# A two-layer graph network on one core: joining two scalar message parts before they are summed

## The chip, the cores and the metric

The kernel runs on one core of a Trainium2 chip. The metric is device time in microseconds (us), from the start of the program to its end; three timed runs of the kernel before gave 4056.61, 4063.45 and 4063.86 us. The engines are named as in the profile: PE (TensorE matmuls), PEld (its weight loads), DVE (VectorE), ACT (ScalarE), POOL (GpSimd), SP (SyncE, which here only starts DMAs).

## The reference, cut to what matters

Two layers run over the same graph: 6250 nodes, 206250 edges sorted by receiving node. The first layer (a weighted sum of neighbours) isn't touched by the change. The second layer computes, for each edge, a message of one scalar part `m0e` (64 channels) and a vector part `m1e` (64 channels x 3), sums them by receiving node, and multiplies the sums by small matrices:

```python
r = silu(silu(silu(edge_rbf @ M1) @ M2) @ M3)
tpw = (r @ M4).reshape(-1, 4, C)                 # C = 64
x0, x1 = up0[snd], up1[snd]                      # rows gathered by sender
sh0, sh1 = edge_sh[:, 0], edge_sh[:, 1:]
m0e = tpw[:, 0] * x0 * sh0 + tpw[:, 3] * sum_x(x1 * sh1) * inv3
m1e = tpw[:, 1] * x0 * sh1 + tpw[:, 2] * x1 * sh0
msg0 = segment_sum(m0e, rcv)
msg1 = segment_sum(m1e, rcv)
A0 = msg0 @ W_lin0
A1 = msg1 @ W_lin1                               # for each of the 3 components
...                                              # products of A0 and A1, matrices, normalisation
```

The scalar message has two parts, one with `tpw[:, 0]` and one with `tpw[:, 3]`. In the kernel before both are summed over edges separately and meet only in the matmul with `W_lin0`.

## The kernel before, in words

After a first stage that normalises the input (to about 56 us of the span), the first layer's edge loop runs to about 1705 us, a stage between the layers to about 1815 us, and the second layer's edge loop to 3869 us. The rest is the read-out stage (lines 1660 to 1772), the last matrices, and the normalisation of the output.

The second layer's edge loop takes the edges in 202 units of 1024. A unit `s` (even or odd) has two batches `j` of 512 edges, and a batch has `G` = 4 groups of 128 edges, one edge a partition. For each batch:

- POOL issues four indirect DMAs (line 1136), each of which gathers 128 rows of 256 floats from the table `up_tab` into `rows_g`. Before a batch it waits until the products that read the same slot of `rows_g` one unit-pair earlier are done (`prods`).
- ACT waits for the four gathers (`got`) and writes `x1s`: 12 activations of 128x64 (line 1419), the three vector components times `sh1`.
- PE makes the radial weights `tpw` in PSUM (line 1434).
- DVE runs `products`: `y = x1s0 + x1s1` (line 1483), `t0, t1 = tpw * x0` (1487), `y += x1s2` (1489), three vector products (1490), and `tpw3 * y` (1492). The six 64-wide blocks a group stand in `prod`.
- PE runs `sums` (lines 1447, 1449, 1450): for each group three matmuls, whose stationary operands are pairs of blocks (128 columns) of `prod`, and whose moving operands are one-hot matrices that hold `sh` already: 128 columns (`sh1` and plain), then 32 and 32 (`sh0`).
- DVE adds the window of 32 nodes into the accumulator `acc` (lines 1502, 1503, 1505).

Within a unit the order of DVE is written out by hand in `unit`: the products of batch 0, the window of the unit before's batch 1, the comparison for the next unit's one-hot matrix (`eq`, line 1163), the products of batch 1, the one-hot times `sh` for the next unit (`hot`, line 1169, two instructions of 128x512), and the window of batch 0. In that order PE does the radial weights of the next batch ahead of the sums of this one. All engines keep this order; semaphores (`got`, `scaled`, `t_ready`, `prods`, `summed`, `added`) tie them together.

In the read-out stage PE multiplies `acc` by `lin_sb`, 320 nodes at a time and two slots `s` in turn (line 1668): 10 matmuls a slot, each of which the trace shows as two passes. ACT and DVE then form the products of `A0` and `A1` for that slot (lines 1709 to 1772), and the slot is free when line 1772 has ended.

The constants are loaded by POOL at the very start (`wts2`, line 287).

## Time and profile before

| | |
|---|---|
| median of three timed runs | 4063.45 us |
| profiled execution, its own time | 4058.82 us |
| its span, first to last instruction | 4056.7 us |
| PE busy | 3675.2 us, 91% |
| PEld busy | 2848.1 us, 70% |
| DVE busy | 2899.7 us, 71% |
| POOL busy | 2809.9 us, 69% |
| ACT busy | 2102.0 us, 52% |
| mean granted TensorE clock | 0.979 |

Busy shares are means over the whole span, and an instruction that is issued back to back may leave fixed gaps that don't count as busy. So the share alone doesn't tell which engine sets the pace of the edge loop; for that one reads, for each engine, what ended its idle time.

### The profile page before, as it was taken

The page shows a single profiled execution, that of the slowest core. Times are in us where ns is not written, and L with a number is a line of the kernel's source. Part 1 is how long each engine was busy: PE and PEld are TensorE (multiplying, and loading weights), DVE is VectorE, ACT ScalarE, POOL GpSimd, SP SyncE. Part 2 cuts the span into 40 slices and gives each one's busy share as a digit, 9 for nine tenths or more (in the row PEclk, how much of TensorE's full clock was granted, in tenths as well). Part 3 has the DMA queues.
Part 4 walks back from the last instruction along what each step waited for, and adds up shares of the span by engine and source line. Part 5 has one row for each costly group of instructions (what it writes and reads, how often), then busy time and mean ns, then how long its engine had stood idle before and what let it go on. Part 6 is the DMA issues. An engine that isn't in the chain of part 4 may idle for free. (4 is left out here: it accounts for less than half of the span.)

```text
span 4056.7 us, 87619 instructions
## 1 busy us (share of the span) xinstructions
PE 3675.2 (91%) x23420; PEld 2848.1 (70%) x23420; DVE 2899.7 (71%) x7504; ACT 2102.0 (52%) x6864; POOL 2809.9 (69%) x2936
## 2 busy tenths in 40 slices
PE   4999999999999999889999999999999999999974
PEld 3878877877877887776666666666666666666654
DVE  7675575576566567367888888888888888888866
ACT  5454354354345345265555555555555555555532
POOL 6777777777777777617777777777777777777702
PEclk9999999999999999999999999999999999999987
DMA  7555555555455555474555555555555455555423
GB/s 224 156 166 151 147 166 150 146 165 155 143 164 157 148 153 162 129 267 130 133 133 132 133 133 134 133 132 133 133 133 132 132 133 132 134 134 132 129 80 115
DMA packets 491309, 587.92 MB, mean 145 GB/s; under 512 B 247997, under 2 KB 345905, under 8 KB 490306
## 3 DMA queue, kind: packets, MB, share of 16 engines
q0 software_dynamic: 139312, 378.46, 34.5%
q1 hardware_dynamic: 314714, 146.43, 12.8%
q10 hardware_dynamic: 37020, 59.89, 4.1%
q8 instruction: 119, 1.95, 0.2%
q14 instruction: 144, 1.18, 0.1%
HBM read 492.38 MB, written 92.12 MB: 144 GB/s over the span
## 5 line engine op out<-in xcount | busy, mean ns | idle before, releaser
L1136 POOL DMA_INDIRECT work<-up_tab,work x1616 | 1540.0, 953 | 496.3 <-issue 454.6
L1419 ACT ACTIVATE work<-work 128x64 f32<-128x64 f32 x4848 | 1201.3, 334 | 835.7 <-DMA work<-up_tab,work 835.7
L598 POOL DMA_INDIRECT acc<-h_tab,rec_sb x1264 | 1196.8, 947 | 476.4 <-issue 414.0
L1447 PE MATMUL ps<-mlp,work 128*128 128x128 f32 x3232 | 763.5, 318 | 147.0 <-DVE work L1492 137.5
L1447 PEld LDWEIGHTS ps<-mlp,work 128*128 128x128 f32 x3232 | 494.4, 192 | 472.4 <-issue 297.4
L1434 PE MATMUL ps<-m_diag,work 128*128 128x512 f32 x1616 | 809.8, 625 | 9.4 <-DMA work<-r_tab 9.4
L783 PEld LDWEIGHTS ps<-work,acc 128*128 128x128 f32 x5056 | 634.2, 192 | 152.2 <-issue 128.0
L783 PE MATMUL ps<-work,acc 128*128 128x128 f32 x5056 | 650.6, 276 | 13.6 <-DVE work L909 13.6
L1450 PE MATMUL ps<-mlp,work 128*128 128x32 f32 x3232 | 630.3, 277 | 0.0
L1449 PE MATMUL ps<-mlp,work 128*128 128x32 f32 x3232 | 498.2, 236 | 0.0
L1450 PEld LDWEIGHTS ps<-mlp,work 128*128 128x128 f32 x3232 | 494.0, 193 | 0.0
L1449 PEld LDWEIGHTS ps<-mlp,work 128*128 128x128 f32 x3232 | 493.3, 193 | 0.0
L635 ACT ACTIVATE edge_sb<-edge_sb 128x128 bf16<-128x128 bf16 x1059 | 347.1, 393 | 196.1 <-DVE edge_sb L931 178.9
L909 DVE TENSOR_SCALAR work<-ps,edge_sb,rec_sb 128x128 f32<-128x128 f32 x1264 | 427.5, 402 | 7.9 <-DVE work L966 1.7
L1434 PEld LDWEIGHTS ps<-m_diag,work 128*128 128x128 f32 x1616 | 282.4, 195 | 209.1 <-issue 199.5
L1490 DVE TENSOR_TENSOR work<-ps,work 128x768 f32<-128x768 f32 x404 | 383.8, 950 | 0.0
L1483 DVE TENSOR_TENSOR work<-work 128x256 f32<-128x256 f32 x404 | 171.8, 425 | 292.3 <-ACT work L1419 285.6
L942 DVE TENSOR_TENSOR acc<-acc,ps 128x343 f32 x352 | 181.3, 515 | 160.7 <-PE ps L793 154.0
L923 DVE TENSOR_TENSOR acc<-acc,ps 128x256 f32 x158 | 66.5, 421 | 310.8 <-PE ps L783 237.8
L1487 DVE TENSOR_TENSOR work<-ps,work 128x512 f32<-128x512 f32 x404 | 275.9, 683 | 0.2 <-PE ps L1434 0.2
L643 ACT ACTIVATE mlp<-ps 128x512 f32<-128x512 f32 x201 | 119.9, 597 | 278.9 <-PE ps L753 278.9
L1169 DVE TENSOR_TENSOR mlp<-mlp,work 128x512 f32<-128x512 f32 x404 | 259.7, 683 | 0.0
(235 smaller groups left out, 4272.5 us busy)
## 6 DMA issues: line engine op xcount, KB each, us to landing
r_tab<-acc ACTq DMA_DIRECT2D x202, 256.0 KB
work<-r_tab SPq DMA_DIRECT2D x202, 256.0 KB
work<-up_tab,work POOLq DMA_INDIRECT x1616
acc<-h_tab,rec_sb POOLq DMA_INDIRECT x1264
mlp<-in_edge_attr SPq DMA_DIRECT2D x199, 64.0 KB
h_tab<-work SPq DMA_DIRECT2D x10, 640.0 KB, 7.6
work<-x_tab SPq DMA_DIRECT2D x1, 6400.0 KB, 21.2
x_tab<-mlp ACTq DMA_DIRECT2D x48, 128.0 KB
```

What stands on the lines that cost most here:

```text
L598: pool.indirect_dma_start(out=rows_1[:, s, q, :], out_offset=None, in_=h_tab, in_offset=bass.IndirectOffsetOnAxis(ap=rec_i[:, i, q:q + 1], ...
L635: last = nc.scalar.activation(hot_lo[:, c % 2, w, :], hot_lo[:, c % 2, 3, :], ACT.Copy, scale=cols[:, 2 + w, c % GC:c % GC + 1])
L783: mm = nc.tensor.matmul(sums_ps[s][:, half * WU:(half + 1) * WU], rows_1[:, s, q, half * P:(half + 1) * P], hot_u[:, s, q, :], start=(q == ...
L909: last = nc.vector.tensor_scalar(hot_u[:, s, q, :], ps[:, IOTA, 0:WU], rel_1[:, q:q + 1], rec_1[:, r, 16 + q:17 + q], ALU.is_equal, ALU.mult)
L1136: pool.indirect_dma_start(out=rows_g[:, s, q, :], out_offset=None, in_=table, in_offset=bass.IndirectOffsetOnAxis(ap=idx[:, s, q:q + 1], a ...
L1419: last = nc.scalar.activation(x1s[:, j, v, g, :], rows_g[:, s, q, (v + 1) * C:(v + 2) * C], ACT.Copy, scale=sh[:, s, a:a + 1])
L1434: mm = nc.tensor.matmul(ps[:, 2 * j + two, :], r3[:, s, (2 * j + two) * P:(2 * j + two + 1) * P], m4_diag[:, :, :].rearrange("p h d -> p ( ...
L1447: nc.tensor.matmul(bank[:, 0:4 * W], pair[:, 2, :], hot[:, 1:5, :].rearrange("p a w -> p (a w)"), start=(g == 0), stop=False)
L1449: nc.tensor.matmul(bank[:, 4 * W:5 * W], pair[:, 0, :], hot[:, 0, :], start=False, stop=False)
L1450: mm = nc.tensor.matmul(bank[:, 5 * W:6 * W], pair[:, 1, :], hot[:, 0, :], start=False, stop=(g == G - 1))
L1487: nc.vector.tensor_tensor(to[:, :, 0:6:5, :], t[:, :, 0:2, :], bc(up[:, :, 0, :], 2, 2), ALU.mult)
L1490: nc.vector.tensor_tensor(to[:, :, 1:4, :], bc(t[:, :, 3, :], 2, 3), up[:, :, 1:4, :], ALU.mult)
```

## The change

The scalar message is now made whole on DVE. ACT writes a further block for each group: `x0 * sh0` into a fifth 64-wide block that the rows of `rows_g` now have (the gathers fill the first 256 floats of 320 as before). DVE multiplies `tpw` with `x0` and with `x0 * sh0` in one instruction, multiplies `tpw3 * y` into block 0, and adds block 0 to block 5, an instruction more; that add now ends `products`. The blocks are then five, not six: the sums take them as 128, 64 and 128 columns, the halves of the accumulator are swapped, and the windows are added in other slices. In the read-out stage 8 matmuls a slot stand where 10 stood. Four small constant loads more are issued at the start.

On DVE, `products` and the `hot` step behind it of one batch 1 (names are the tiles written and read, `work` holds `x1s`, `y`, `rows_g` and `prod`, `ps` is PSUM, `mlp` the one-hot matrices). Before:

```order
L1483 TENSOR_TENSOR work<-work 128x256
L1487 TENSOR_TENSOR work<-ps,work 128x4x2x64
L1488 REGISTER_ALU
L1489 TENSOR_TENSOR work<-work 128x256
L1490 TENSOR_TENSOR work<-ps,work 128x4x192
L1492 TENSOR_TENSOR work<-ps,work 128x4x64
L1169 TENSOR_TENSOR mlp<-mlp,work 128x4x128 x2
```

The same place of the changed kernel, where the lines have moved by four or one:

```order
L1487 TENSOR_TENSOR work<-work 128x256
L1491 TENSOR_TENSOR work<-ps,work 128x4x128
L1492 REGISTER_ALU
L1493 TENSOR_TENSOR work<-work 128x256
L1495 TENSOR_TENSOR work<-ps,work 128x4x64
L1496 TENSOR_TENSOR work<-ps,work 128x4x192
L1499 TENSOR_TENSOR work<-work 128x4x64
L1170 TENSOR_TENSOR mlp<-mlp,work 128x4x128 x2
```

The product with `y` has moved ahead of the vector products, right behind the instruction that writes `y`; the add L1499 is new, and `hot` stands behind it.

On ACT, the loop's instructions of three batches before (with the semaphores that each waits for):

```order
L1419 ACTIVATE work<-work 128x64 [waits y_ready1,got3_01]
L1419 ACTIVATE work<-work 128x64 x11
L1414 REGISTER_ALU [waits got3_10,edge3_1]
L1419 ACTIVATE work<-work 128x64 [waits y_ready0]
L1419 ACTIVATE work<-work 128x64 x11
L1419 ACTIVATE work<-work 128x64 [waits y_ready1,got3_11]
L1419 ACTIVATE work<-work 128x64 x11
```

And one batch of the changed kernel, up to the next batch's wait:

```order
L1421 ACTIVATE work<-work 128x64 [waits y_ready1,got3_01]
L1421 ACTIVATE work<-work 128x64 x2
L1423 ACTIVATE work<-work 128x64
L1421 ACTIVATE work<-work 128x64 x3
L1423 ACTIVATE work<-work 128x64
L1421 ACTIVATE work<-work 128x64 x3
L1423 ACTIVATE work<-work 128x64
L1421 ACTIVATE work<-work 128x64 x3
L1423 ACTIVATE work<-work 128x64
L1416 REGISTER_ALU [waits got3_10,edge3_1]
```

A batch has 16 activations of the same shape where it had 12, and the signal to DVE comes behind the sixteenth.

The diff:

```diff
@@ -204,11 +204,12 @@
         for lo in range(2):
             r = slice(lo * C, (lo + 1) * C)
             wts += [(m2_sb[r, r], m2), (m3_sb[r, r], m3)]
-            wts2 += [(m4_sb[r, 0:2, :], m4v[:, 0:2, :]), (m4_sb[r, 2, :], m4v[:, 3, :]), (m4_sb[r, 3, :], m4v[:, 2, :])]
+            wts2 += [(m4_sb[r, b, :], m4v[:, (1, 0, 3, 2)[b], :]) for b in range(4)]
             wts2 += [(up_sb[r, 0, r], (w_up0, w_up1)[lo]), (up_sb[r, 1, r], w_up1),
                      (sc_sb[r, 0, r], (w_sc0, w_sc1)[lo]), (sc_sb[r, 1, r], w_sc1),
                      (wb_sb[r, 0, r], w_b0), (wb_sb[r, 1, r], w_b1),
-                     (lin_sb[0:C, 0, lo, r], w_lin0), (lin_sb[C:P, 1, lo, r], w_lin1), (lin_sb[0:C, 2, lo, r], w_lin1),
+                     (lin_sb[C:P, 0, lo, r], w_lin0), (lin_sb[0:C, 1, lo, r], w_lin1),
+                     (lin_sb[0:C, 2, lo, r], w_lin1), (lin_sb[C:P, 2, lo, r], w_lin1),
                      (wc_sb[r, 0:5], wc0), (wc_sb[r, 5:9], wc1)]
         for i, v in enumerate((gamma0, beta0, gamma1)):
             wts2.append((gb_sb[:, i, :], v.unsqueeze(0).to_broadcast([P, C])))
@@ -424,10 +425,10 @@
 
 
 
-        rows_g = work[:, 0:2 * 8 * D].rearrange("p (s k d) -> p s k d", s=2, k=8)
-        prod = work[:, 4096:7168].rearrange("p (j k b c) -> p j k b c", j=2, k=G, b=6)
-        x1s = work[:, 7168:8704].rearrange("p (j v g c) -> p j v g c", j=2, v=3, g=G)
-        y = work[:, 8704:8960].rearrange("p (g c) -> p g c", g=G)
+        rows_g = work[:, 0:2 * 8 * 5 * C].rearrange("p (s k d) -> p s k d", s=2, k=8)
+        prod = work[:, 5120:8192].rearrange("p (j k b c) -> p j k b c", j=2, k=G, b=6)
+        x1s = work[:, 8192:9728].rearrange("p (j v g c) -> p j v g c", j=2, v=3, g=G)
+        y = work[:, 9728:9984].rearrange("p (g c) -> p g c", g=G)
         onehot = mlp[:, :].rearrange("p (s k a w) -> p s k a w", s=2, k=8, a=5)
         rel = work[:, 10496:10504]
         idx = work[:, 10504:10520].bitcast(I32).rearrange("p (s k) -> p s k", s=2)
@@ -1134,7 +1135,7 @@
                             for g in range(G):
                                 q = j * G + g
                                 pool.indirect_dma_start(
-                                    out=rows_g[:, s, q, :], out_offset=None, in_=table,
+                                    out=rows_g[:, s, q, 0:D], out_offset=None, in_=table,
                                     in_offset=bass.IndirectOffsetOnAxis(ap=idx[:, s, q:q + 1], axis=0),
                                 ).then_inc(S["got"][s][j], 16)
 
@@ -1384,6 +1385,7 @@
         prods = [[sem(f"prods{s}{j}") for j in range(2)] for s in range(2)]
         scaled = [[sem(f"scaled{s}{j}") for j in range(2)] for s in range(2)]
         y_part = sem("y_part")
+        part_one, part_two = sem("part_one"), sem("part_two")
         y_ready = [sem(f"y_ready{j}") for j in range(2)]
         add_one = sem("add_below")
         acc2_zero = sem("acc2_zero")
@@ -1416,8 +1418,10 @@
                                     q = j * G + g
                                     for v in range(3):
                                         a = 4 * q + v + 1
-                                        last = nc.scalar.activation(x1s[:, j, v, g, :], rows_g[:, s, q, (v + 1) * C:(v + 2) * C],
-                                                                    ACT.Copy, scale=sh[:, s, a:a + 1])
+                                        nc.scalar.activation(x1s[:, j, v, g, :], rows_g[:, s, q, (v + 1) * C:(v + 2) * C],
+                                                             ACT.Copy, scale=sh[:, s, a:a + 1])
+                                    last = nc.scalar.activation(rows_g[:, s, q, D:D + C], rows_g[:, s, q, 0:C],
+                                                                ACT.Copy, scale=sh[:, s, 4 * q:4 * q + 1])
                                 last.then_inc(scaled[s][j], 1)
                     act.sem_inc(S3["settled"], 1)
 
@@ -1446,7 +1450,7 @@
                         pair = prod[:, j, g, :, :].rearrange("p (b two) c -> p b (two c)", two=2)
                         nc.tensor.matmul(bank[:, 0:4 * W], pair[:, 2, :], hot[:, 1:5, :].rearrange("p a w -> p (a w)"),
                                          start=(g == 0), stop=False)
-                        nc.tensor.matmul(bank[:, 4 * W:5 * W], pair[:, 0, :], hot[:, 0, :], start=False, stop=False)
+                        nc.tensor.matmul(bank[0:C, 4 * W:5 * W], prod[:, j, g, 1, :], hot[:, 0, :], start=False, stop=False)
                         mm = nc.tensor.matmul(bank[:, 5 * W:6 * W], pair[:, 1, :], hot[:, 0, :], start=False, stop=(g == G - 1))
                     mm.then_inc(S3["summed"][s][j], 1)
 
@@ -1476,7 +1480,7 @@
                     def products(s, j, k, use, gu):
 
                         t = ps[:, 2 * j:2 * j + 2, :].rearrange("p a (g b c) -> p (a g) b c", g=2, b=4)
-                        up = rows_g[:, s, j * G:(j + 1) * G, :].rearrange("p g (b c) -> p g b c", b=4)
+                        up = rows_g[:, s, j * G:(j + 1) * G, :].rearrange("p g (b c) -> p g b c", b=5)
                         to = prod[:, j, :, :, :]
                         dve.wait_ge(scaled[s][j], use + 1)
                         dve.wait_ge(prods[(s + 1 - j) % 2][1 - j], use + (s if j == 0 else 1))
@@ -1484,12 +1488,15 @@
                         dve.wait_ge(t_ready[s][j], use + 1)
                         dve.wait_ge(S3["got"][s][j], k * (16 * G) + 16 * G)
                         dve.wait_ge(S3["summed"][1 - s][j], use + s)
-                        nc.vector.tensor_tensor(to[:, :, 0:6:5, :], t[:, :, 0:2, :], bc(up[:, :, 0, :], 2, 2), ALU.mult)
+                        nc.vector.tensor_tensor(to[:, :, 4:6, :], t[:, :, 0:2, :], up[:, :, 0:5:4, :], ALU.mult).then_inc(part_one, 1)
                         dve.wait_ge(y_part, gu * 2 + (j + 1))
                         nc.vector.tensor_tensor(y, y, x1s[:, j, 2], ALU.add).then_inc(y_ready[j], 1)
+                        dve.wait_ge(y_ready[j], gu + 1)
+                        nc.vector.tensor_tensor(to[:, :, 0, :], t[:, :, 2, :], y, ALU.mult).then_inc(part_two, 1)
                         nc.vector.tensor_tensor(to[:, :, 1:4, :], bc(t[:, :, 3, :], 2, 3), up[:, :, 1:4, :], ALU.mult)
-                        dve.wait_ge(y_ready[j], gu + 1)
-                        nc.vector.tensor_tensor(to[:, :, 4, :], t[:, :, 2, :], y, ALU.mult).then_inc(prods[s][j], 1)
+                        dve.wait_ge(part_one, gu * 2 + (j + 1))
+                        dve.wait_ge(part_two, gu * 2 + (j + 1))
+                        nc.vector.tensor_tensor(to[:, :, 5, :], to[:, :, 5, :], to[:, :, 0, :], ALU.add).then_inc(prods[s][j], 1)
 
                     def add_window(u, use, gu, s, j):
 
@@ -1498,11 +1505,12 @@
 
                         dve.wait_ge(S3["added"][1 - j], gu + j)
                         sums = ps[:, 6 + j, 0:6 * W].rearrange("p (q w) -> p q w", q=6)
-                        below, m0, both = acc[C:P, 0:3, ds(b, W)], acc[0:C, 0, ds(b, W)], acc[:, 0:3:2, ds(b, W)]
-                        nc.vector.tensor_tensor(below, below, sums[C:P, 0:3, :], ALU.add).then_inc(add_one, 1)
-                        nc.vector.tensor_tensor(m0, m0, sums[0:C, 3, :], ALU.add).then_inc(add_one, 1)
+                        vectors, more = acc[0:C, 0:3, ds(b, W)], acc[0:C, 0:2, ds(b, W)]
+                        below = acc[C:P, 0:3:2, ds(b, W)]
+                        nc.vector.tensor_tensor(vectors, vectors, sums[0:C, 0:3, :], ALU.add).then_inc(add_one, 1)
+                        nc.vector.tensor_tensor(below, below, sums[C:P, 3:6:2, :], ALU.add).then_inc(add_one, 1)
                         dve.wait_ge(add_one, gu * 4 + (2 * j + 2))
-                        nc.vector.tensor_tensor(both, both, sums[:, 4:6, :], ALU.add).then_inc(S3["added"][j], 1)
+                        nc.vector.tensor_tensor(more, more, sums[0:C, 4:6, :], ALU.add).then_inc(S3["added"][j], 1)
 
                     def unit(k, s, first=False, last=False):
 
@@ -1662,7 +1670,7 @@
                         n = (k * 2 + s) * BN
                         pe.wait_ge(u_el[s], k * 9)
 
-                        for q, parts in enumerate((((0, 0),), ((0, 1),), ((1, 1), (2, 2)), ((2, 1),))):
+                        for q, parts in enumerate((((0, 0),), ((0, 1),), ((1, 1),), ((2, 2),))):
                             for h in range(2):
                                 for b, wl in parts:
                                     mm = nc.tensor.matmul(ps[:, 4 * s + q, 0:BN], lin_sb[:, wl, h, :], acc[:, b, ds(n + h * HN, BN)],
```

## Rows read from the trace of the kernel before

**Rows 1.** The page's first part: busy time of each engine, share, instructions.

```profile
PE 3675.2 (91%) x23420; PEld 2848.1 (70%) x23420; DVE 2899.7 (71%) x7504; ACT 2102.0 (52%) x6864; POOL 2809.9 (69%) x2936
```

**Rows 2.** Waits of POOL, 1850 to 3850 us: total us, times, longest.

```profile
POOL work L1136 <- issue: 447.5, 1469, 0.3
```

**Rows 3.** The page's costliest groups: busy us, mean ns, then idle before.

```profile
L1136 POOL DMA_INDIRECT work<-up_tab,work x1616 | 1540.0, 953 | 496.3 <-issue 454.6
...
L598 POOL DMA_INDIRECT acc<-h_tab,rec_sb x1264 | 1196.8, 947 | 476.4 <-issue 414.0
```

**Rows 4.** Timeline of POOL: start us, us, instruction; gathers of one unit.

```profile
2512.64 0.95 POOL L1136 DMA_INDIRECT work<-up_tab,work  x1 [0.30 <-issue]
2513.89 1.02 POOL L1136 DMA_INDIRECT work<-up_tab,work  x1 [0.30 <-issue]
```

**Rows 5.** Timeline of ACT and DVE, the batch 1 of that unit.

```profile
2507.94 2.97 ACT L1419 ACTIVATE work<-work 128x64 f32<-128x64 f32 x12 [1.88 <-DMA work<-up_tab,work]
...
2510.94 0.42 DVE L1483 TENSOR_TENSOR work<-work 128x256 f32<-128x256 f32 x1 [1.17 <-ACT work L1419]
2511.28 0.68 DVE L1487 TENSOR_TENSOR work<-ps,work 128x512 f32<-128x512 f32 x1
2511.88 0.42 DVE L1489 TENSOR_TENSOR work<-work 128x256 f32<-128x256 f32 x1
2512.22 0.95 DVE L1490 TENSOR_TENSOR work<-ps,work 128x768 f32<-128x768 f32 x1
2513.08 0.42 DVE L1492 TENSOR_TENSOR work<-ps,work 128x256 f32<-128x256 f32 x1
2513.41 1.28 DVE L1169 TENSOR_TENSOR mlp<-mlp,work 128x512 f32<-128x512 f32 x2
...
2515.02 0.18 DVE L1503 TENSOR_TENSOR acc<-acc,ps 64x32 f32 x1
2515.24 0.22 DVE L1505 TENSOR_TENSOR acc<-acc,ps 128x64 f32 x1
```

**Rows 6.** Timeline of the loop's first units: POOL and DVE.

```profile
1831.63 0.42 DVE L1483 TENSOR_TENSOR work<-work 128x256 f32<-128x256 f32 x1 [5.35 <-ACT work L1419]
1831.73 1.14 POOL L1136 DMA_INDIRECT work<-up_tab,work  x1 [0.30 <-issue]
...
1838.72 1.28 DVE L1169 TENSOR_TENSOR mlp<-mlp,work 128x512 f32<-128x512 f32 x2
...
1839.42 1.41 POOL L1136 DMA_INDIRECT work<-up_tab,work  x1 [0.30 <-issue]
```

**Rows 7.** Groups by shape, 1850 to 3850 us: busy, mean ns, idle before.

```profile
L1419 ACT ACTIVATE work<-work 128x64 f32<-128x64 f32 x4774 | 1182.9, 334 | 815.7 <-DMA work<-up_tab,work 815.7
...
L1169 DVE TENSOR_TENSOR mlp<-mlp,work 128x512 f32<-128x512 f32 x398 | 255.9, 683 | 0.0
L1483 DVE TENSOR_TENSOR work<-work 128x256 f32<-128x256 f32 x398 | 169.3, 425 | 278.6 <-ACT work L1419 271.8
L1489 DVE TENSOR_TENSOR work<-work 128x256 f32<-128x256 f32 x398 | 165.2, 415 | 0.0
```

**Rows 8.** Timeline of PE at the sums of a batch 0.

```profile
2508.77 0.48 PE L1447 MATMUL ps<-mlp,work 128*128 128x128 f32 x2 [0.63 <-DVE work L1492]
```

**Rows 9.** The chain that ended last, the read-out stage: start us, us, what.

```profile
3870.59 8.17 PE ps L1668 x20
...
3884.90 5.66 PE ps L1668 x20
...
3903.17 7.24 PE ps L1668 x20
```

**Rows 10.** Timeline of POOL and DVE in the read-out stage.

```profile
3891.43 6.93 POOL L1654 TENSOR_TENSOR work<-work,gb_sb 128x3200 f32<-128x3200 f32 x1 [37.85 <-DMA work<-x_tab]
3891.64 7.07 DVE L1752 TENSOR_TENSOR mlp<-mlp 128x320 f32<-128x320 f32 x1 [1.53 <-ACT mlp L1709]
```

**Rows 11.** Timeline of POOL at the start of the program.

```profile
59.66 1.03 POOL L598 DMA_INDIRECT acc<-h_tab,rec_sb  x1 [27.86 <-issue]
```

## The prediction

> **What bounds the kernel now.** I read the page's busy shares first: PE is the busiest engine with 91% [rows 1], and a reader would guess that lighter matmuls make the kernel faster. Then I read, for the second edge loop, what ended each engine's idle time. PE's idle time there ends with DVE's last product of a batch [rows 8], ACT's with the landing of a gather, DVE's with ACT [rows 5, 7]. POOL alone waits for nobody: its idle pieces end by "issue", 0.3 us at most [rows 2]. So POOL sets the pace, though it is only 69% busy over the span: 1616 gathers with 1540.0 us busy and 496.3 us of fixed gaps make 2036 us [rows 3], which is the loop. A gather and its gap are 0.95 + 0.30 = 1.25 us, a unit has eight: 10.0 us, and all others follow in step.
>
> The third view, the timeline, shows the one thing that stretches a gather. The gather at 1839.42 took 1.41 instead of 0.95 us; DVE's two `hot` instructions (L1169, both operands in SBUF) ran from 1838.72 to 1840.00, and the gather ended 0.83 after them [rows 6]. The one at 1831.73 took 1.14; L1483 (also SBUF with SBUF) ended at 1832.05, and the gather 0.82 after it [rows 6]. Both fit one reading: 0.12 us after its start a gather needs something that such a DVE instruction holds, waits to that instruction's end, and then has 0.83 left. A DVE instruction with a PSUM operand doesn't hold it: at 2512.64 + 0.12 = 2512.76 L1490 is running, and that gather takes 0.95 [rows 4, 5]. In the steady unit the point falls at 2513.89 + 0.12 = 2514.01, inside the first `hot` instruction, which ends at 2513.41 + 0.68 = 2514.09 [rows 4, 5, 7]: 0.08 to wait, and the gather takes 1.02. So before, the loop loses little: the mean gather of this loop is 953 ns, that of the first layer, 947 [rows 3], a difference of 10 us in 1616, or 0.05 a unit.
>
> **The change part by part.** *Where `hot` moves to.* DVE's work on a batch 1 starts when ACT ends, and ACT starts when that batch's fourth gather has landed, so `hot` hangs on POOL's clock by a fixed chain, and what matters is by how much the chain grows, against 1.25. ACT: 12 activations take 2.97, one 0.334 [rows 5, 7], so each further one costs (2.97 - 0.33) / 11 = 0.24; four cost 0.96. DVE: from L1483 to L1492, behind which `hot` starts 0.33 later, it was 2513.08 - 2510.94 = 2.14 [rows 5]. Now it is 0.34 to the 512-wide product, 0.60 to the second half of `y`, then the product with `y`, which must wait for `y` to be written. L1503 and L1505 show such a dependence: 0.22 from start to start, 0.18 of it the first one [rows 5], so 0.04 behind the end; 0.42 + 0.04 = 0.46. Then 0.34 to the vector products (as L1489 to L1490) and 0.86 to the new add (as L1490 to L1492) [rows 5]: 2.60, or 0.46 more. Together `hot` starts 0.96 + 0.46 = 1.42 later after the same gather.
>
> *What that costs.* 1.42 is one gather (1.25) and 0.17. In the unit above `hot` would run from 2513.41 + 1.42 = 2514.83, its first instruction to 2515.51. The gather at 2513.89 passes freely, the next starts at 2515.14 and reaches its point at 2515.26: it waits 0.25, where 0.08 was waited before. That is 0.17 a unit, and 202 units make **+34 us**. The gather that is held is the one on whose landing the next `hot` hangs, so the delay moves both alike and doesn't cure itself. The other instructions with two SBUF operands miss the points: L1483's successor runs 2511.90 to 2512.32 (points at 2511.51 and 2512.76), the second half of `y` 2512.84 to 2513.26 (next point 2514.01), the new add 2514.50 to 2514.92 (next 2515.26). The nearest miss is that of `y`, by 0.08.
>
> From both sides: without the dependence stall the step is 0.34 (L1489 to L1490 [rows 5]), `hot` moves by 1.30, and the loop grows by 0.05 x 202 = 10. The moved loads of `r_tab` and the edge data, which follow ACT's signal 0.96 later, may shift a landing by some 0.15, of which the trace shows nothing: 0.32 x 202 = 65. I take 0.17, since each of its pieces is a row of the same shape.
>
> The Trainium skill's page "SBUF — State Buffer", sections "SBUF: two separate sides" and "Who interferes with whom", has a rule for this: a VectorE instruction with two SBUF inputs contends with a GpSimd instruction that reads SBUF, and the one that begins first keeps the shared ports for its whole length. The first half is what the stretched gathers show [rows 6]. By the second half a gather that runs would also stop DVE, and the new add, begun inside a gather (0.95 of every 1.25 us), would be stretched to that gather's end. Against it: L1483 and L1489 keep means of 425 and 415 ns [rows 7] in a loop where gathers run three quarters of the time, and L1752 with 7.07 us beside POOL's L1654 [rows 10] shows what a true hold looks like.
>
> *What hides elsewhere.* PE: the 64-column stationary operand costs at most what 128 columns do and at least nothing; PE waits for DVE's last product by 0.63 [rows 8], so either only changes how long it waits. DVE's own load: 0.34 for the add, 0.12 for the stall, 0.04 for a wider window add (L1505 against L1503 [rows 5]), twice a unit: 1.0 of the 1.4 that it idles a unit ahead of L1483 (278.6 in 199 units [rows 7]), so DVE stays under POOL's 10.0; without that cover each 0.1 would cost 20 us. ACT: 2 x 3.93 = 7.9 of 10.0. The slots of `rows_g` come free 1.4 later; POOL's waits show nothing but issue [rows 2], and a slot is filled again two units (20 us) after. The four loads more at the start stand ahead of 27.86 us that POOL idles [rows 11].
>
> *The read-out stage.* A slot has 16 passes instead of 20. The chain runs through six such PE pieces, of which the first three took 8.17, 5.66 and 7.24 [rows 9]; a fifth off each is 1.6 + 1.1 + 1.4, and 1.1 for each of the others, 7.4 at most. POOL's L1654 starts when a load lands and holds DVE for 7 us [rows 10], and DVE's products for two slots fill most of a turn, so I take **-6** (0 to -7.4). The last unit drains 1.4 later and its sums are shorter: **+1**.
>
> Sum, against the profiled execution: 4058.8 + 34 - 6 + 1 = **4088 us**. The median of the runs lies 4.6 above that execution; this is left to the range. With the ends: 4058.8 + 10 - 7.4 + 1 = 4062, and 4058.8 + 65 - 6 + 1 = 4119.
>
> **The rivals.** (a) *The second hold.* If the chain is 0.1 shorter or longer than reckoned, another instruction catches a point: `y`, up to 0.4 a unit, or the add in batches 0 when DVE comes late. At +0.45 a unit the loop grows by 91: 4145. For it: `y` misses by 0.08 only. Against: its pieces are measured rows.
> (b) *The points are missed.* If `hot` moves by 1.17 or a little less, the point falls at the end of its first instruction, as nearly as before, and the loop stays: 4058.8 - 6 + 1 = 4054; with every stretch gone, 10 less, 4044. For it: before, it sits within 0.08 of that end. Against: four activations and one add can hardly cost 0.25 less than their rows.
> (c) *PE is the bound after all*, as its 91% suggests. Then 64-column loads would pay; but gathers without any stretch still take 1616 x 1.25 = 2020, so 4040 is the floor. Against it: POOL waits for nothing but issue, and PE for DVE [rows 2, 8]. By the Trainium skill's page "TensorE: Matmul & The Clock Gate", section "LDWEIGHTS (loading the stationary operand)", the time of a weight load goes with its columns, so half of them would take half the time; no row here has a 64-column load.
> (d) *The lighter PE loses its clock.* At 1.2 instead of 2.4 GHz the work that fills 91% of PE's time [rows 1] would take about 1.8 times a unit, some 8 us more; held for a tenth of the units, 160 us: 4214. Against: PE would then be busy throughout, and only its waits for DVE [rows 8] grow.
> (e) *Gathers stop DVE* for whole instructions: half a gather for each new add is 2 x 0.5 a unit on a DVE with 0.4 to spare, 0.6 x 202 = 121: 4175. This is the second half of the Trainium skill's rule named above.
>
> **How the numbers follow.** Forecast 0.75; (a) 0.09; (b) 0.10; (c) 0.02; (d) 0.02; (e) 0.02. A measurement of this kernel can tell about 0.2%, here 8 us. Slower by more: the forecast but for its low end (0.69), (a), (d), (e), 0.82 in all; the same: the low end and half of (b), 0.11; faster: the rest, 0.07. The forecast's own range is 4062 to 4119; the nearer half of (b), at 4054, is taken in, so the range is 4053 to 4119, and it leaves out (a), the rest of (b), (c), (d) and (e), 0.2 in all.
>
> **What would show it.** In the changed profile the mean gather of the loop should rise from 953 to about 974 ns (34 us in 1616), with one gather in eight at about 1.15 to 1.2, each beginning inside the first `hot` instruction; POOL should still wait for issue alone. PE's idle time ahead of the sums should grow, and the PE pieces of the read-out stage be a fifth shorter. If POOL waits for products, or the gathers keep 953 ns, I am wrong.

## The result, and the profile after

The changed kernel takes **4243.39 us** (median of four executions, 4242.19 to 4252.01) where the kernel before takes 4061.4 (4056.61 to 4063.86): 1.0457 times as long, 95% interval 1.0445 to 1.0469. The forecast was 4088, its range ended at 4119. Its sign came out right, but by luck: the loss comes from PE, which the forecast had put at nothing. What was missed is 155 us. The ratios of the experiments below are each taken against runs of the kernel before that stood beside them (medians 4060.8 to 4065.2 us).

The first part of the page of the changed kernel, busy time and the granted clock over 40 slices; it answers to [rows 1]:

```profile
span 4241.1 us, 89967 instructions
...
PE 3996.4 (94%) x23380; PEld 2971.3 (70%) x23380; DVE 3072.3 (72%) x7908; ACT 2487.8 (59%) x8480; POOL 2881.1 (68%) x2940
...
PEclk9999999999999999989999999999999999999987
```

PE has 40 instructions fewer and narrower loads, and is busy 321 us longer. The next view cuts two stretches of 900 us out of the second edge loop: length, then busy time of PE, PEld, DVE, ACT and POOL, then the granted clock. First the kernel before, then the changed one:

```profile
2000.00:2900.00 900.00, 838.27 (x5015) 604.96 (x5013) 732.47 (x1793) 532.60 (x2150) 681.85 (x717) 0.99 0.51 133
```

```profile
2000.00:2900.00 900.00, 900.00 (x4574) 606.35 (x4572) 737.50 (x1796) 641.47 (x2613) 652.99 (x657) 0.95 0.45 121
2900.00:3800.00 900.00, 900.00 (x4604) 608.40 (x4604) 742.30 (x1808) 645.62 (x2630) 652.78 (x657) 0.95 0.45 122
```

PE no longer waits at all, and it gets through 9% fewer matmuls (4574 for 5015) in the same time. PE is the bound of this loop now. The waits say the same (1900 to 3800 us: who waits for whom, total us, times, longest):

```profile
POOL work L1137 <- issue: 467.8, 1332, 2.1
ACT work L1421 <- DVE work L1493: 424.2, 258, 3.2
...
DVE work L1491 <- PE ps L1438: 136.7, 202, 1.9
DVE acc L1510 <- PE ps L1454: 122.0, 173, 1.0
...
POOL work L1137 <- DVE work L1499: 54.0, 53, 2.3
```

POOL, whose idle pieces before were 0.3 us at most [rows 2], waits up to 2.3 us for products, and up to 2.1 us where the profile names no cause ("issue"); DVE waits for PE's matmuls, ACT for DVE. Everyone is late behind PE.

**Where PE's time comes from.** A group of edges has three matmuls, L1451, L1453 and L1454 (L1447, L1449 and L1450 before). The timeline of PE at full clock (start us, us), one group and the start of the next, before:

```profile
2509.46 0.47 PE L1447 MATMUL ps<-mlp,work 128*128 128x128 f32 x2
2509.76 0.31 PE L1449 MATMUL ps<-mlp,work 128*128 128x32 f32 x2
2509.91 0.39 PE L1450 MATMUL ps<-mlp,work 128*128 128x32 f32 x2
2510.13 0.47 PE L1447 MATMUL ps<-mlp,work 128*128 128x128 f32 x2
```

and after:

```profile
2500.64 0.47 PE L1451 MATMUL ps<-mlp,work 128*128 128x128 f32 x2
2501.03 0.30 PE L1453 MATMUL ps<-mlp,work 128*64 128x32 f32 x2
2501.27 0.41 PE L1454 MATMUL ps<-mlp,work 128*128 128x32 f32 x2
2501.51 0.47 PE L1451 MATMUL ps<-mlp,work 128*128 128x128 f32 x2
```

From one L1447 to the next it was 0.67 us, from one L1451 to the next it is 0.87. The narrow matmul itself is no longer than the wide one (0.30 for 0.31), but it starts 0.39 behind its forerunner where it was 0.30, and the wide one after it 0.24 behind it where it was 0.15. The weight loads (PEld) of the changed kernel show where the time goes. A row stands for two loads, as each of these matmuls is made in two passes:

```profile
2500.61 0.30 PEld L1451 LDWEIGHTS ps<-mlp,work 128*128 128x128 f32 x2
2501.03 0.19 PEld L1453 LDWEIGHTS ps<-mlp,work 128*64 128x64 f32 x2
2501.26 0.30 PEld L1454 LDWEIGHTS ps<-mlp,work 128*128 128x128 f32 x2
2501.48 0.30 PEld L1451 LDWEIGHTS ps<-mlp,work 128*128 128x128 f32 x2
```

The load of 64 columns is shorter (0.19 for 0.30), as a reader would hope, but its row starts 0.42 behind the row ahead of it; in the trace of before the same three rows start at 2509.43, 2509.65 and 2509.88, 0.22 apart. Pass by pass (medians, 1900 to 3800 us): in the kernel before, the load of L1449 starts 0.002 us after the last pass of L1447 has begun; in the changed kernel the narrow load of L1453 starts 0.203 after the last pass of L1451 has begun, and the wide load behind it 0.151 after the last narrow pass has. The Trainium skill's page "TensorEngine Tiling (Array Packing)", section "Key Properties", has a rule: changing the tiling mode drains the TensorE. The rows agree with it as far as they go, if a 64-column operand counts as another mode, which is a reading: a wait stands at each change of width.

Four groups make 0.8 us a batch. Back to back, PE needs 5.21 us for a batch now, and so some 4.40 before (four times 0.20 less); POOL's four gathers allow 5.04 (2030 us in 403 intervals from batch to batch). The narrow loads carried PE past POOL.

**And the clock.** The start of each batch's radial matmuls (L1438) in one piece of the changed kernel:

```profile
2449.59 1.96 PE L1438 MATMUL ps<-m_diag,work 128*128 128x512 f32 x4
2454.80 3.48 PE L1438 MATMUL ps<-m_diag,work 128*128 128x512 f32 x4
2461.70 3.55 PE L1438 MATMUL ps<-m_diag,work 128*128 128x512 f32 x4
2468.61 1.92 PE L1438 MATMUL ps<-m_diag,work 128*128 128x512 f32 x2
```

At the full level (2.4 GHz) they take 1.96 us and the batch 5.21 (2449.59 to 2454.80). Where the granted clock falls to 1.2 GHz under them they take 3.5 and the batch 6.9. The granted clock (the number ahead of the last two) over the first batch and over the second one's radial matmuls:

```profile
2449.59:2454.80 5.21, 5.21 (x30) 3.61 (x30) 4.41 (x12) 3.85 (x17) 3.99 (x5) 1.00 0.40 103
2454.80:2458.28 3.48, 3.48 (x7) 1.50 (x7) 1.41 (x5) 2.18 (x10) 2.56 (x4) 0.54 0.34 100
```

That happens in 68 of the 403 intervals, mostly in strings of two to four batches; before, in 10. The sum over the intervals: 335 with a mean of 5.24 and 68 with 6.85, where all had a mean of 5.04: 335 x 0.20 + 68 x 1.81 = 67 + 123 = 190 us. The read-out stage gives some 5 back, and the spans differ by 184.4.

### The profile page after: what moved, and what is told of

It is laid out like the page before. It is cut to its first block and busy times, and to the rows that moved or that the text cites. A ratio compares the mean times of both kernels' runs of the same rounds, so it can differ in the third digit from the quotient of the medians.

```text
span 4241.1 us, 89967 instructions
## 1 busy us (share of the span) xinstructions
PE 3996.4 (94%) x23380; PEld 2971.3 (70%) x23380; DVE 3072.3 (72%) x7908; ACT 2487.8 (59%) x8480; POOL 2881.1 (68%) x2940
## 5 line engine op out<-in xcount | busy, mean ns | idle before, releaser
L1137 POOL DMA_INDIRECT work<-up_tab,work x1616 | 1608.6, 995 | 609.7 <-issue 543.4
L1421 ACT ACTIVATE work<-work 128x64 f32<-128x64 f32 x4848 | 1315.1, 334 | 633.8 <-DVE work L1493 475.4
L1438 PE MATMUL ps<-m_diag,work 128*128 128x512 f32 x1616 | 904.5, 688 | 9.6 <-DMA work<-r_tab 9.6
L1451 PE MATMUL ps<-mlp,work 128*128 128x128 f32 x3232 | 729.9, 308 | 6.3 <-DVE work L1499 6.3
L1451 PEld LDWEIGHTS ps<-mlp,work 128*128 128x128 f32 x3232 | 537.8, 197 | 236.1 <-issue 236.1
L1454 PE MATMUL ps<-mlp,work 128*128 128x32 f32 x3232 | 662.0, 287 | 0.0
L1423 ACT ACTIVATE work<-work 128x64 f32<-128x64 f32 x1616 | 537.6, 333 | 0.0
L1454 PEld LDWEIGHTS ps<-mlp,work 128*128 128x128 f32 x3232 | 482.1, 188 | 65.9
L1453 PE MATMUL ps<-mlp,work 128*64 128x32 f32 x3232 | 488.7, 233 | 0.0
L1438 PEld LDWEIGHTS ps<-m_diag,work 128*128 128x128 f32 x1616 | 301.9, 207 | 240.8 <-issue 231.0
L1453 PEld LDWEIGHTS ps<-mlp,work 128*64 128x64 f32 x3232 | 309.4, 135 | 196.4 <-issue 3.5
L1491 DVE TENSOR_TENSOR work<-ps,work 128x512 f32<-128x512 f32 x404 | 278.8, 690 | 163.0 <-PE ps L1438 157.1
L629 ACT ACTIVATE acc<-ident 128x1360 f32<-128x1360 f32 (+2 forms) x56 | 78.0, 1392 | 338.9 <-PE ps L804 326.9
```

Source lines behind the costliest of these rows:

```text
L1137: pool.indirect_dma_start(out=rows_g[:, s, q, 0:D], out_offset=None, in_=table, in_offset=bass.IndirectOffsetOnAxis(ap=idx[:, s, q:q + 1], ...
L1421: nc.scalar.activation(x1s[:, j, v, g, :], rows_g[:, s, q, (v + 1) * C:(v + 2) * C], ACT.Copy, scale=sh[:, s, a:a + 1])
L1423: last = nc.scalar.activation(rows_g[:, s, q, D:D + C], rows_g[:, s, q, 0:C], ACT.Copy, scale=sh[:, s, 4 * q:4 * q + 1])
L1438: mm = nc.tensor.matmul(ps[:, 2 * j + two, :], r3[:, s, (2 * j + two) * P:(2 * j + two + 1) * P], m4_diag[:, :, :].rearrange("p h d -> p ( ...
L1451: nc.tensor.matmul(bank[:, 0:4 * W], pair[:, 2, :], hot[:, 1:5, :].rearrange("p a w -> p (a w)"), start=(g == 0), stop=False)
L1453: nc.tensor.matmul(bank[0:C, 4 * W:5 * W], prod[:, j, g, 1, :], hot[:, 0, :], start=False, stop=False)
```

## The experiments

### Is it the width of the second matmul?

The theory: the narrow second matmul makes PE's batch longer than POOL's, and without it the forecast's sum holds. Two kernels ask from both sides. *a_wide* is the changed kernel with 128 columns in that matmul again; the upper half that it sums beside is never used:

```
-  nc.tensor.matmul(bank[0:C, 4 * W:5 * W], prod[:, j, g, 1, :], hot[:, 0, :], ...
+  nc.tensor.matmul(bank[:, 4 * W:5 * W], prod[:, j, g, 1:3, :].rearrange("p b c -> p (b c)"), hot[:, 0, :], ...
```

> The changed kernel, but the matmul with 64 stationary columns takes 128 (blocks 1 and 2; the upper half of its sums is read by nobody). Theory N (the narrow matmul among wide ones is the cost): a group of sums falls from 0.87 back to 0.67 us, PE waits again, POOL sets the pace with nothing but issue ahead of its gathers, and what is left of the forecast holds: 4088 us, within 4062 to 4119, mean gather about 974 ns, one wait of about 0.25 us a unit inside the first hot instruction. Theory L (the longer ACT and DVE chain is the cost): it stays above 4200.

It took 4087.71 us, 1.006 times the kernel before (1.0043 to 1.0076). The forecast had said 4088. Theory L's 4200 is not near.

*b_narrow* is the kernel before with nothing but this matmul made narrow:

```
-  nc.tensor.matmul(bank[:, 4 * W:5 * W], pair[:, 0, :], hot[:, 0, :], ...
+  nc.tensor.matmul(bank[0:C, 4 * W:5 * W], prod[:, j, g, 0, :], hot[:, 0, :], ...
```

> The kernel before, where the second matmul of each group takes 64 stationary columns; block 1 is left out of the sums. N: groups of 0.87 us, a batch of 5.2 us on PE, PE busy throughout, the granted clock falling again and again as in the changed kernel: 4225 to 4255 us. L: no change, 4055 to 4065.

It took 4257.1 us, 1.0474 (1.0454 to 1.0494), with PE busy for 900.00 of 900 us in the loop and 5.21 us a batch. That is 2 us above the range of theory N and far from theory L's 4065. The narrow matmul alone makes the whole loss; what else the change does (the 0.6% of a_wide) adds nothing to it while PE is the bound.

### The load or the change of width?

Two orders of the same matmuls in the changed kernel. *a_grouped* makes the four narrow matmuls of a batch one after the other, so that the width changes twice a batch and not eight times:

```
-  for g in range(G): first(g); second(g); third(g)
+  first(0)
+  for g in range(G): second(g)
+  third(0)
+  for g in range(1, G): first(g); third(g)
```

> The changed kernel with the four narrow matmuls of a batch one behind the other, so that the width changes twice a batch and not eight times. N, as a cost of each change of width (0.1 us): a batch falls to 4.6 to 4.9 us on PE, POOL sets the pace, as a_wide: 4062 to 4119 us. N2, as a cost of each narrow load, whatever stands ahead of it: 4235 to 4250 as the changed kernel.

It took 4090.87 us, 1.0075 (1.0058 to 1.0092). Its timeline has all four narrow matmuls, eight passes, in one row:

```profile
2501.21 0.48 PE L1453 MATMUL ps<-mlp,work 128*128 128x128 f32 x2 [0.67 <-DVE work L1515]
2501.62 0.65 PE L1458 MATMUL ps<-mlp,work 128*64 128x32 f32 x8
2502.20 0.41 PE L1462 MATMUL ps<-mlp,work 128*128 128x32 f32 x2
```

Behind one another the narrow matmuls start 0.12 to 0.14 us apart (at 2501.62, 2501.76, 2501.88 and 2501.99); the 0.58 from the first of them to the next wide one include the wait at the way out. PE waits for DVE again (0.67). A price for each narrow load, theory N2, would have kept the time above 4235: it is the change that costs.

*a_last* puts the narrow matmul last in a group (first, third, second), but in the batch's last group, where the third must close the sums:

```
-  for g in range(G): first(g); second(g); third(g)
+  for g in range(G - 1): first(g); third(g); second(g)
+  first(G - 1); second(G - 1); third(G - 1)
```

> The changed kernel with the narrow matmul behind the 32-column matmul instead of the 128-column one, in three of four groups; as many changes of width. If a change of width costs a fixed drain: as the changed kernel, 4235 to 4250. If the narrow load only waits for the long 128-column matmul ahead of it to end: a batch of about 4.7 to 4.9 us and 4062 to 4130.

It took 4097.33 us, 1.0077 (1.0052 to 1.0102). A group, from one L1453 to the next:

```profile
2502.99 0.49 PE L1453 MATMUL ps<-mlp,work 128*128 128x128 f32 x2
2503.31 0.31 PE L1462 MATMUL ps<-mlp,work 128*128 128x32 f32 x2
2503.55 0.30 PE L1458 MATMUL ps<-mlp,work 128*64 128x32 f32 x2
2503.78 0.49 PE L1453 MATMUL ps<-mlp,work 128*128 128x128 f32 x2
```

It takes 0.79: 0.12 more than 0.67, where the order of the change costs 0.20. The first step, from the long matmul to the next, is nearly what it was (0.32 for 0.30), as no width changes there; the two steps at the changes take 0.24 and 0.23, where the second and third step before took 0.15 and 0.22. The time lies in the range of the second theory (the narrow load only waits for the long matmul), but the passes speak against it: the narrow load starts 0.204 us after the last pass ahead of it has begun, behind a 32-column matmul here as behind the 128-column one (0.203) in the changed kernel, and the wide load behind it 0.151 in both. The wait at a change is the same in both orders; in this one a narrow matmul stands where the slower third step stood, and that gives 0.08 of the 0.20 back. A batch has 4.97 us, just under POOL's pace, so most of the loss is gone though PE is nearly always busy (887.62 of 900 us). A price that was only a little smaller cost little: this kernel takes 0.8% more than the kernel before, a_wide 0.6%.

### Why is the clock lost?

Three kernels were to tell whether the half-clock batches come from the changes of width or from a PE that never waits. *w_split* is a_wide with the first matmul made as two of 64 moving columns: a fourth load in each group, all of 128 columns.

```
-  matmul(bank[:, 0:4 * W], pair[:, 2, :], hot[:, 1:5, :] ...
+  matmul(bank[:, 0:2 * W], pair[:, 2, :], hot[:, 1:3, :] ...
+  matmul(bank[:, 2 * W:4 * W], pair[:, 2, :], hot[:, 3:5, :] ...
```

> The kernel with the wide second matmul, in which the first matmul of a group (128 moving columns) is made as two of 64 with the same 128-column stationary operand: four weight loads of 128 columns in a group instead of three, no change of width anywhere. If every pass is set by its weight load (0.112 us a pass, two passes for each), a group takes 4 x 0.224 = 0.90 us on PE instead of 0.67, and a batch 1.72 + 4 x 0.90 = 5.3 us, longer than POOL's 5.03. Theory P (all that the narrow matmul did was to make PE's batch longer than POOL's, and the half-clock radial passes came from PE that never rests at such a period): the same picture without any narrow load, PE busy throughout, 50 to 80 batches with half-clock radial passes, 4240 to 4310 us. Rival C (the half-clock batches come from the changes of width): PE sets the pace at full clock, 1830 + 404 x 5.3 + 203 = 4160 to 4190 us, with some 10 half-clock batches. If a pass costs less than its load and the batch stays under 5.0 us, 4085 to 4100, which would tell neither.

Its four executions took 4259, 6149, 6153 and 6155 us. Of the profiled one (6153 us, span 6150.8 us) a window of the loop:

```profile
2500.00:2700.00 200.00, 200.00 (x700) 158.68 (x699) 88.31 (x215) 74.62 (x304) 77.00 (x79) 0.50 0.25 65
```

In this execution PE is busy throughout at the lower level, 1.2 GHz, in the whole loop, and a batch takes 10.24 us. The 4259 us lie in theory P's range (4240 to 4310) and not in rival C's (4160 to 4190), with a mean granted clock of 0.96 over the span, as in the changed kernel (0.956). So the clock can be lost without any change of width. That execution left no trace in which its half-clock batches could be counted. What makes the other three take 6150 us stood in neither theory, and it stays open.

*a_three* is the changed kernel with `for g in range(G - 1)` in the sums: changes of width, but a PE with time to spare.

> The changed kernel (narrow second matmul in every group) with the fourth of the four groups of each batch left out of the sums, so that a part of the messages is missing in the output. The changes of width stay, three narrow matmuls a batch, but a PE batch is 5.21 - 0.87 = 4.34 us, below POOL's 5.03. Theory P (a narrow matmul costs time only where it makes PE's batch longer than POOL's, and the half-clock radial passes come with a PE that never rests): PE waits for DVE again, groups still take 0.87 us, some 10 to 25 half-clock batches, 4080 to 4095 us, as with the wide matmul. Rival C (the changes of width lower the clock or hold the other engines by themselves): 40 half-clock batches or more, or a time above 4110.

*w_split3* does the same to w_split: no change of width, and time to spare.

> The kernel with the wide second matmul and the first matmul made as two of 64 columns (four weight loads of 128 columns a group, no change of width), with the fourth of the four groups of each batch left out of the sums, so that a part of the messages is missing in the output. A group took 1.70 us at half clock in the run with all four groups, so about 0.85 at full clock, and a batch is 1.72 + 3 x 0.85 = 4.27 us: PE waits for DVE again. Theory P (PE loses the clock for long where it never rests): 10 to 45 half-clock batches, as in the other kernels in which PE waits for DVE, 4080 to 4100 us, where the same loads without the rests took up to 6155. Rival L (it is the fourth weight load of a group that takes the clock): half clock for most of the loop, above 4300 us. Beside it, rival C (changes of width lower the clock): well under the 50 half-clock batches that the narrow kernel with three groups shows.

They took 4116.37 us (1.0116, 1.0100 to 1.0132) and 4115.97 (1.0112, 1.0079 to 1.0145). PE waits in both (816.11 and 848.96 us busy of 900). Taken alone, a_three speaks for rival C: 50 half-clock batches and a time above 4110. But w_split3 has 58 of them without a change of width, so the clock is lost as often without them. Rival L's 4300 didn't come either. Theory P misses in both: PE waits, and yet there are many more half-clock batches than before, and the times lie above P's 4095 and 4100. Counted as batches whose radial matmuls take over 2.2 us, of 404:

| kernel | half-clock batches | PE waits in the loop |
|---|---|---|
| before | 10 | yes |
| a_last | 11 | hardly |
| w_stale, a_wide, a_grouped | 18, 21, 23 | yes |
| w_eq_y, w_eq, w_y, w_hot2 | 30, 32, 36, 43 | yes |
| a_three, w_split3 | 50, 58 | yes |
| after, b_narrow | 68, 74 | no |
| w_split | 402 | no |

Each count is of one profiled execution. The mean granted clock of the other executions agrees: 0.976 to 0.981 in every one of the kernel before and 0.978 to 0.981 in a_last, 0.951 to 0.963 in a_three and w_split3, 0.955 to 0.958 in the changed kernel. a_last, busy for 99% of the time, loses the clock as seldom as the kernel before. What sets how often it falls is open; no run here settles it. What the runs do show is its price. Where PE never waits, all of a half-clock batch's 1.7 us goes into the end. With time to spare a part is taken up by PE's waits: the loop of a_three is 29 us longer than that of a_wide with 29 half-clock batches more, about 1 us for each.

### Is the rest of the forecast, the held gather, right?

The prediction put +34 us on one gather in eight: it meets the first `hot` instruction and waits to that instruction's end. That a_wide's time agreed could be chance. Its timeline, DVE's pair of `hot` instructions and POOL's gather:

```profile
2502.95 1.29 DVE L1170 TENSOR_TENSOR mlp<-mlp,work 128x512 f32<-128x512 f32 x2
2503.32 1.13 POOL L1137 DMA_INDIRECT work<-up_tab,work  x1 [0.30 <-DVE work L1499]
2504.76 0.94 POOL L1137 DMA_INDIRECT work<-up_tab,work  x1 [0.30 <-issue]
```

The first of the pair ends at 2502.95 + 0.68 = 2503.63; the gather's point is 2503.32 + 0.12 = 2503.44; it waits 0.19 and takes 0.945 + 0.19 = 1.13. Of the 202 units 198 have this, 0.21 us each. Two kernels move `hot` by a little and change nothing else of note. *w_y* swaps two products, to take away the wait of the product with `y` for the instruction right ahead of it:

```
-  tensor_tensor(to[:, :, 0, :], t[:, :, 2, :], y, ...)
   tensor_tensor(to[:, :, 1:4, :], ...)
+  tensor_tensor(to[:, :, 0, :], t[:, :, 2, :], y, ...)
```

> The kernel with the wide second matmul (4087.7 us), in which DVE multiplies the vectors before the product with y, as the kernel before did: the product with y no longer stands right behind the instruction that writes y, so the stall of some 0.12 us goes and the hot instructions start that much earlier after the same gather. Theory H (the rest of the loss is the hold of one gather in eight by the first hot instruction, about 0.25 us a unit, to the end of that instruction): the held gather waits some 0.12 less, 202 x 0.12 = 24 us less, 4064 us (4055 to 4072), mean gather of the loop about 962 ns. Rival W (the rest of the loss is the added work of ACT and DVE, not where hot falls): the stall was hidden, 4085 to 4090.

It took 4101.45 us, 1.0089 (1.0074 to 1.0105): slower, against both theories as written. The edit had missed its aim. The add that joins the two parts now stands right behind the product it needs, and waits instead:

```profile
2501.99 0.41 DVE L1496 TENSOR_TENSOR work<-ps,work 128x256 f32<-128x256 f32 x1
2502.50 0.43 DVE L1499 TENSOR_TENSOR work<-work 128x256 f32<-128x256 f32 x1
2502.84 1.29 DVE L1170 TENSOR_TENSOR mlp<-mlp,work 128x512 f32<-128x512 f32 x2
...
2503.12 1.23 POOL L1137 DMA_INDIRECT work<-up_tab,work  x1 [0.30 <-DVE work L1499]
```

So `hot` came later, not earlier, and the hold grew: 2502.84 + 0.68 - 2503.24 = 0.28, and the gather takes 1.23. *w_stale* really takes the wait away, with another operand in its place:

```
-  dve.wait_ge(y_ready[j], gu + 1)
-  tensor_tensor(to[:, :, 0, :], t[:, :, 2, :], y, ...)
+  tensor_tensor(to[:, :, 0, :], t[:, :, 2, :], up[:, :, 1, :], ...)
```

> The kernel with the wide second matmul, in which the product with y takes one of the gathered vector blocks as its operand and not y (the third message block is thus wrong), so that it needn't wait for the instruction right ahead of it: DVE's chain is some 0.11 us shorter and nothing else is changed. Theory H (the rest of the loss is one gather in eight, held to the end of the first hot instruction; so the time goes with the place of hot): the last gather of each unit is held 0.10 us where it was 0.21, 198 x 0.11 = 22 us less, 1.0008 to 1.003 times the kernel before (it was 1.006 with the stall, and 1.0089 where hot came 0.06 later). Rival W (the added work of ACT and DVE): 1.005 to 1.007.

It took 4067.68 us, 1.0009 (1.0000 to 1.0018), with no instruction added or left out: theory H's low end, where rival W had 1.005 to 1.007. The gather waits 2501.55 + 0.68 - (2502.05 + 0.12) = 0.06 here:

```profile
2501.55 1.29 DVE L1170 TENSOR_TENSOR mlp<-mlp,work 128x512 f32<-128x512 f32 x2
2502.05 1.01 POOL L1137 DMA_INDIRECT work<-up_tab,work  x1 [0.31 <-issue]
```

| kernel | `hot` after the end of the eighth gather, us | held gathers, their sum, us | ratio |
|---|---|---|---|
| before | 7.29 | 140, 9.8 | 1 |
| w_stale | 8.59 | 191, 17.4 | 1.0009 |
| a_wide | 8.70 | 198, 42.0 | 1.0060 |
| w_y | 8.79 | 183, 51.2 | 1.0089 |

In the last three rows each 0.1 us by which `hot` comes later is about 0.1 more for one gather in eight, and the time follows. The distance from before to a_wide is 1.41; the prediction's sum had 1.42.

Two kernels tried to use this and bring `hot` to where no gather meets it. *w_eq* moves DVE's `eq` instruction directly ahead of `hot`; *w_eq_y* has that and the swap of w_y:

```
-  if not last: eq_(gu + 1)
   products(s, 1, k, use, gu)
-  if not last: hot_(gu + 1)
+  if not last: eq_(gu + 1); hot_(gu + 1)
```

> The kernel with the wide second matmul, in which DVE's eq instruction of the next unit (about 0.43 us) stands directly ahead of hot, behind the products of the second batch, and not ahead of these. No work is added or left out; DVE had idle time where eq stood, so hot starts some 0.4 us later after the same gather. Theory H (the hold): the gathers' point then falls just ahead of the first hot instruction and the next one at the end of the second, so the hold of about 0.25 us a unit goes to 0 to 0.06; the loop nears 1616 x 1.25 = 2020 us and the time is 4041 to 4053, below the kernel before (4060.8), mean gather 948 to 955 ns. Rival W (the added work): hot and what follows it come 0.4 us later, no gain, 4087 to 4100.

> Both edits together: eq directly ahead of hot, and the vector products ahead of the product with y. Hot starts some 0.3 us later than in the kernel with the wide second matmul alone. Theory H: the point falls within 0.1 us of the start of the first hot instruction. If an instruction holds a gather only when it has begun before the point, the hold is gone as in the run with eq alone, 4041 to 4053; if the point falls just inside it, the gather waits nearly the whole instruction, up to 0.55 us a unit, and the time goes up to 4160. Either is theory H; 4080 to 4095 with a mean gather near 975 ns would speak against it.

They took 4091.65 us (1.0066, 1.0052 to 1.0080) and 4107.61 (1.0106, 1.0090 to 1.0121). *w_hot2* makes `hot` inside the products of the second batch, behind L1491:

> The kernel with the wide second matmul, in which DVE makes the hot instructions of the next unit inside the products of the second batch, behind the product with the 512 wide operand and ahead of the second half of y. No work is added; hot starts 2.0 us earlier after the same gather, and that batch's sums are released 1.2 us later. Theory H: the gathers' points, 1.25 apart, fell 0.48 into the hot pair; they now fall 0.03 ahead of its start or later, and 1.22 into it, where the second of the two ends: 0 to 0.06 us a unit and not 0.21. PE has the 0.6 us a batch that it waits for DVE to take up the later sums. 4045 to 4060 where the kernel before has 4061 to 4065, ratio 0.996 to 0.999. Rival W (DVE and PE are what is late): the later sums cost what PE waits then, 4090 to 4200.

It took 4083.93 us, 1.0056 (1.0040 to 1.0072). None gets below the kernel before, which theory H had asked of w_eq and w_hot2. w_eq lies in rival W's range, w_hot2 in neither, and w_eq_y in the wide second branch of theory H (up to 4160), but not by what that branch said. Rival W is answered by w_stale, which has all of the added work and is back at 1.0009. The traces show what the edits did to the gathers. In w_eq the median place of `hot` is where it should be, 9.23 behind the gather, but a quarter of the units have it at 9.48 or later, where nine in ten of a_wide's lie between 8.64 and 8.74. `hot` still holds gathers for 24 us in all (42 in a_wide), and other instructions with two SBUF operands catch more of them: the second half of `y` for 11 us (4 in a_wide), its first half for 6 (1), the new add for 7 (under 1). All holds together are 49 us, where a_wide has 51 and w_eq_y 60. In w_hot2 the gather ahead of the eighth is held 0.15 us, in 168 units; all holds together are 36 us, in an execution of 4078.56 us that is the shortest of six (to 4102.86). The pair of `hot` takes 1.29 us, and from gather to gather it is 1.25: of points so close one always falls into the pair, and only one near the end of an instruction waits little. The kernel before already sat near the best place, the end of the first `hot` instruction. So none of these versions beats it.

## Why the prediction was wrong, step by step

**The step that failed** is in the part on what hides elsewhere: "the 64-column stationary operand costs at most what 128 columns do and at least nothing; PE waits for DVE's last product by 0.63 [rows 8], so either only changes how long it waits". The bounds were those of the load by itself. No row of the kernel before had a load of another width, and the price is not in the load but between the loads: 0.20 us a group, 0.8 a batch. Measured against the 0.63 that PE waited [rows 8], which the same sentence had in hand, that is past the end of the cover. The prediction said how much cover there was and not what would happen past it; 0.16 us a group was enough to make PE the bound, and that should have been an end of the range. The sign that came out right owes nothing to the forecast's cause, the held gather.

**POOL sets the pace:** right of the kernel before and of ten of the kernels run, wrong after, in b_narrow and in w_split. In those ten no idle piece of POOL between the loop's gathers is over 0.32 us, and the sum 4058.8 + (busy time of the loop's gathers - 1540.0) - 5 gives the time of the profiled execution within 7 us, with the page's group of them; that of a_wide is

```profile
L1137 POOL DMA_INDIRECT work<-up_tab,work x1616 | 1578.2, 977 | 496.8 <-issue 394.4
```

which makes 4092 where 4091 was measured (w_stale 4063 and 4066, w_split3 4133 and 4133). That of the changed kernel is

```profile
L1137 POOL DMA_INDIRECT work<-up_tab,work x1616 | 1608.6, 995 | 609.7 <-issue 543.4
```

4122 by the sum, and 4243 measured: the idle time beside the gathers is 609.7 and no longer the fixed 496 of [rows 3]. Of the 113 us more, waits for the new add, which ends the products, are the part that the profile names (54.0 us in 53 waits from 1900 to 3800 us, the fixed gaps in them included); the rest is booked as issue.

**The hold of the gathers:** right, as soon as PE is off the path: a mean gather of 977 ns in a_wide where 974 was forecast, one in eight, at the first `hot` instruction, for 42.0 - 9.8 = 32 us where it had 34. Some 6 us more came from other instructions, above all the second half of `y` and `eq`; the forecast had `y` miss every point, and didn't reckon with `eq`. In the changed kernel itself gathers are stretched as well (995 ns), but PE, busy for 900 of 900 us, waits for none of it.

**Rival (e), gathers stop DVE:** it didn't happen. The new add, L1499, has a mean of 422 ns in the changed kernel and 415 in a_wide, as L1483 and L1489 had [rows 7], beside gathers that run three quarters of the time. The half of the Trainium skill's rule (page "SBUF — State Buffer", section "SBUF: two separate sides") by which whichever of the two begins first keeps the ports for its whole instruction holds here for DVE against a gather, not for a gather against DVE.

**Rival (d), the clock,** had 4214 and 2 in 100. Its price was near (half the clock in a sixth of the batches, 123 us where it had 160), but not its cause: PE had more to do and not less. It was set aside because "PE would then be busy throughout", and that is what came.

**Rival (c), PE as the bound,** was told only in the direction of a gain. PE's 91% [rows 1] was weighed only as proof that it isn't the bound, and not as the small distance from being it: 4.40 us of matmuls in a batch of 5.04, 13%.

**The read-out stage** came out as a sum, not piece by piece. The chain of the changed kernel (start us, us):

```profile
4060.62 7.33 PE ps L1676 x16
4074.10 4.58 PE ps L1676 x16
4091.54 7.23 PE ps L1676 x16
```

8.17, 5.66 and 7.24 [rows 9] became 7.33, 4.58 and 7.23: a tenth, a fifth and nothing, where a fifth off each had been reckoned. With the longer drain the end of a_wide follows its last gather by 198.45 us, where it was 203.09: -4.6 for the -6 and +1 of the forecast.

## What to carry to other kernels

Narrowing a stationary operand is no pure saving: if its neighbours keep another width, count the changes of width, and group equal widths together. For an engine that "only waits", write down how much longer it may take before it sets the pace, and compare every price that the trace doesn't show with that; here the first step past it came with half-clock batches that cost more (123 us) than the step itself (67). A single agreeing time is weak evidence for a mechanism: moving its cause by a tenth of a microsecond to both sides was what settled the held gather.

## What the runs showed of the hardware that I had not expected

- The loads of a 64-column matmul behind those of a 128-column one start 0.42 us after them and not 0.22 (after, before); narrow matmuls in a row start 0.12 to 0.14 apart (a_grouped). The wait stands at each change of width, in both orders of the wide matmuls (after, a_last).
- The same program ran its loop at 1.2 GHz from end to end in three of four executions (w_split, 10.24 us a batch with PE busy throughout in the profiled one, 6150 us in all), and took 4259 us in the fourth; what decides it is open.
- Small edits that leave PE its waits move the number of half-clock batches between 10 and 58 of 404, by no rule that I found.
